# Routing as single interleaved steps, x1 computed from gathered rows, six chunks of tokens, early expert blocks in two stages

### Which function is being tuned?

```python
def _L0_attn_ref(x, w_norm, W_in, lambda_log, W_out):
    x_norm = _rmsnorm(x, w_norm)
    gate_a, gate_r, v = jnp.split(jnp.einsum('btd,de->bte', x_norm, W_in), 3, axis=-1)
    a, r, v = sigmoid(gate_a), sigmoid(gate_r), gelu(v)
    u = (1.0 - a) * (r * v) * sigmoid(lambda_log)
    # scan over t:  h = a[t] * h + u[t];  ys[t] = h
    return x + jnp.einsum('bte,ed->btd', y, W_out)

def _L0_ffn_ref(x, w1, w2, router_w):            # E = 8, TOPK = 2, INTER = 256
    probs = softmax(x @ router_w.T)
    topk_w, sel = jax.lax.top_k(probs, TOPK)
    combine = (one_hot(sel, E) * topk_w[..., None]).sum(axis=1)
    h = jnp.einsum('td,eid->tei', x, w1)
    y = h[..., INTER:] * silu(h[..., :INTER])
    return jnp.einsum('tei,ehi,te->th', y, w2, combine)

x = _layernorm(x + _L0_attn_ref(x, ...))         # x1 below
x = _layernorm(x + _L0_ffn_ref(x, ...))
```

### Which lines change?

- Six chunks of 2, 3, 3, 3, 3 and 2 groups. Early blocks in two stages: 5 blocks after three chunks (32 tiles), 12 more after four chunks (44 tiles), 17 in all (34 evaluations).
- x1 isn't computed before the scatter. The row that is scattered is the sum before the norm (in place in `rows`, which takes the room of `x_in`) with scale and shift behind it; ScalarE normalises each block after it was gathered (`x1`), ahead of its transpose.
- Each step of the routing, formerly a chain of linked VectorE instructions within one part, is a part of its own in the timetable, with steps of other work between.
- 15 of 16 gate decays go from VectorE to ScalarE. A table load of Gelu stands at ScalarE's start.
- 20 matmuls of constant ones at TensorE's start and 20 more (`warm`) at places of the timetable.
- Late evaluations use four banks for hidden rows instead of three.
- The timetable is new throughout.

```diff
-CHUNK_GROUPS = (2, 4, 4, 4, 2)
+CHUNK_GROUPS = (2, 3, 3, 3, 3, 2)
...
-EARLY_CHUNKS = 3
-EARLY_TILES = FIRST_TILE[EARLY_CHUNKS]
-EARLY = max(EARLY_TILES - (CLASSES - 1), 0)
+STAGES = ((3, 5), (4, 17))
+STAGE_FIRST = [0] + [blocks for _, blocks in STAGES]
+EARLY_CHUNKS = STAGES[-1][0]
+EARLY = STAGES[-1][1]
...
-ROW = TOKEN_AT + 1
+SCALE_AT = TOKEN_AT + 1
+SHIFT_AT = TOKEN_AT + 2
+ROW = TOKEN_AT + 3
...
-DECAY_ACT = ()
+DECAY_ACT = tuple(range(1,16))
...
-H_RING = 3
-LATE_H = ("h0", "h1", "h2")
-LATE_TURNS = ("x", "p")
+H_RING = 4
+LATE_H = ("h0", "h1", "h2", "p")
+LATE_TURNS = ("x", "q")
+WARM_UP = 20
...
     "up": (
-        2559, 2580, 2599, 2642, 2683, 2714, 2818, 2850, 2891, 2940, 2993, 3033, 3092, 3120, 3250, 3278, 3306,
+        2280, 2344, 2373, 2448, 2475, 2502, 2529, 2556, 2583, 2643, 2672, 2702, 2729, 2761, 2788, 2847, 2878,
...
             def load_rows(b):
-                if b == 0:
-                    for k in range(EARLY_CHUNKS):
-                        sp_once.wait_ge(scattered[k], 16 * (FIRST_TILE[k + 1] - FIRST_TILE[k]))
-                    sp_once.wait_ge(early_rows_known, 1)
-                    sp_once.wait_ge(w_turned, W_TURNS)
+                stage = stage_of(b)
+                for k in range(STAGES[stage][0]):
+                    sp_once.wait_ge(scattered[k], 16 * (FIRST_TILE[k + 1] - FIRST_TILE[k]))
+                sp_once.wait_ge(early_rows_known, stage + 1)
+                sp_once.wait_ge(w_turned, W_TURNS)
...
             def scatter(i):
...
-                if i % TPG == 0:
-                    gp_once.wait_ge(x1_ready, i // TPG + 1)
+                gp_once.wait_ge(z_ready, 2 * (i // TPG + 1))
+                gp_once.wait_ge(ln_ready, batch_of(LN_BATCHES, i // TPG) + 1)
                 gp.indirect_dma_start(sorted_rows, bass.IndirectOffsetOnAxis(ap=slot_i[:, i:i + 1], axis=0),
-                                      x1_row[:].bitcast(I32)[:, i % ROW_RING, :], None).then_inc(scattered[k], 16)
+                                      rows_i[:, i, :], None).then_inc(scattered[k], 16)
...
+            def warm(_):
+                nc.tensor.matmul(banks["u"][:].rearrange("p (i c) -> p i c", c=P), ones[:], for_each(ones[:], 4), start=True,
+                                 stop=True)
+
+            pe_once.wait_ge(ones_ready, 1)
+            for _ in range(WARM_UP):
+                warm(_)
             pe_once.wait_ge(ident_ready, 1)
...
             def turn_rows(b):
-                if b < EARLY:
-                    pe_once.wait_ge(early_loaded[b % LOAD_RING], 16 * (b // LOAD_RING + 1))
-                else:
-                    n = b - EARLY
-                    pe_once.wait_ge(xr_ready[n % GATHER_RING], 16 * (n // GATHER_RING + 1))
+                pe_once.wait_ge(x1_ready, b + 1)
...
+            nc.scalar.activation(gelu_of_half[:], half[:], ACT.Gelu).then_inc(gelu_loaded, 1)
...
-            def x1(g):
-                act_once.wait_ge(ln_ready, batch_of(LN_BATCHES, g) + 1)
-                if g * TPG >= ROW_RING:
-                    k = chunk_of(g - ROW_RING // TPG)
-                    act_once.wait_ge(scattered[k], 16 * (FIRST_TILE[k + 1] - FIRST_TILE[k]))
-                for j in range(TPG):
-                    i = g * TPG + j
-                    last = nc.scalar.activation(x1_row[:, i % ROW_RING, 0:D], z[:, i, :], ACT.Identity,
-                                                bias=shift[:, i:i + 1], scale=rstd[:, i:i + 1])
-                last.then_inc(x1_ready, 1)
+            def x1(b):
+                if b < EARLY:
+                    act_once.wait_ge(early_loaded[b % LOAD_RING], 16 * (b // LOAD_RING + 1))
+                else:
+                    n = b - EARLY
+                    act_once.wait_ge(xr_ready[n % GATHER_RING], 16 * (n // GATHER_RING + 1))
+                nc.scalar.activation(xr[:, b, 0:D], xr[:, b, 0:D], ACT.Identity, bias=xr[:, b, SHIFT_AT:SHIFT_AT + 1],
+                                     scale=xr[:, b, SCALE_AT:SCALE_AT + 1]).then_inc(x1_ready, 1)
...
-            def find_top(k, r, values):
-
+            def top_1(k):
                 t, n = chunk_tiles(k)
-                a = tied[:, 0:n, :]
-                link(nc.vector.tensor_reduce(top[:, r, t], values, AX.X, ALU.max))
-                link(nc.vector.tensor_tensor(a, values, over(top[:, r, t], E), ALU.is_equal))
-                link(nc.vector.tensor_tensor(a, a, for_each(power[:], n), ALU.mult))
-                link(nc.vector.tensor_reduce(pick_key[:, r, t], a, AX.X, ALU.max))
+                dve_once.wait_ge(logits_summed, k + 1)
+                step("top_1", k, nc.vector.tensor_reduce(top[:, 0, t], logits[:, k % 2, 0:n, :], AX.X, ALU.max))
+
+            def tie_1(k):
+                t, n = chunk_tiles(k)
+                after("top_1", k)
+                step("tie_1", k, nc.vector.tensor_tensor(tied[:, 0, 0:n, :], logits[:, k % 2, 0:n, :], over(top[:, 0, t], E),
+                                                         ALU.is_equal))
```

More of the change, by code:

```diff
@@ new lines @@
+    "copy_weights": (
+        764, 1337, 1374, 1454, 1491, 1600, 1669, 1698, 1768, 1819, 1872, 1910
+    ),
+    "scatter": (
[4 rows of a table added]
+    ),
+    "class_experts": (
+        512,
+    ),
+    "read_logits": (
+        352, 736, 1100, 1335, 1959, 2431
+    ),
+    "sum_logits": (
+        473, 917, 1316, 1711, 2171, 2461
+    ),
+    "top_1": (
+        509, 932, 1331, 1718, 2187, 2467
+    ),
+    "tie_1": (
+        536, 948, 1338, 1724, 2214, 2472
+    ),
+    "key_1": (
+        551, 975, 1352, 1734, 2220, 2478
+    ),
@@ new lines @@
+    "pick_1": (
+        569, 994, 1358, 1740, 2226, 2488
+    ),
+    "first": (
+        584, 1009, 1364, 1746, 2232, 2495
+    ),
+    "gap": (
+        599, 1028, 1373, 1752, 2241, 2518
+    ),
+    "exp_shift": (
+        604, 1158, 1714, 1798, 2524, 2575
+    ),
+    "exps": (
+        610, 1171, 1724, 1829, 2543, 2738
+    ),
+    "others": (
+        601, 1025, 1370, 1756, 2238, 2505
+    ),
+    "top_2": (
+        607, 1032, 1377, 1763, 2245, 2516
+    ),
+    "tie_2": (
+        622, 1059, 1392, 1769, 2255, 2521
+    ),
@@ new lines @@
+    "key_2": (
+        648, 1082, 1414, 1783, 2261, 2549
+    ),
+    "pick_2": (
+        653, 1097, 1441, 1790, 2267, 2556
+    ),
+    "both_key": (
+        659, 1104, 1467, 1796, 2277, 2561
+    ),
+    "hot": (
+        663, 1112, 1472, 1802, 2283, 2584
+    ),
+    "second": (
+        660, 1121, 1457, 1810, 2273, 2571
+    ),
+    "mark_second": (
+        669, 1154, 1469, 1816, 2279, 2603
+    ),
+    "sum_exps": (
+        651, 1227, 1766, 1840, 2581, 2866
+    ),
+    "exp_inv": (
+        656, 1233, 1773, 1846, 2590, 2880
+    ),
@@ new lines @@
+    "weigh": (
+        679, 1230, 1759, 1837, 2578, 2772
+    ),
+    "rank": (
+        672, 1124, 1512, 1813, 2298, 2601
+    ),
+    "class_end": (
+        715, 1173, 1560, 1860, 2350, 2635
+    ),
+    "hot_slots": (
+        730, 1187, 1564, 1867, 2359, 2640
+    ),
+    "sum_slots": (
+        739, 1218, 1579, 1878, 2370, 2658
+    ),
+    "slots": (
+        769, 1235, 1597, 1956, 2392, 2668
+    ),
+    "weights": (
+        688, 1238, 1787, 1850, 2600, 2898
+    ),
+    "e_count": (
+        1573, 1865
+    ),
@@ new lines @@
+    "e_full": (
+        1577, 1875
+    ),
+    "e_avail": (
+        1595, 1886
+    ),
+    "e_end": (
+        1600, 1900
+    ),
+    "e_jump": (
+        1602, 1902
+    ),
+    "e_gone": (
+        1604, 1907
+    ),
+    "e_steps": (
+        1611, 1962
+    ),
+    "e_sum": (
+        1618, 1973
+    ),
+    "e_place": (
+        1626, 1985
+    ),
+    "early_rows": (
+        1684, 2010
+    ),
+    "e_first": (
+        1650, 1991
+    ),
+    "e_second": (
+        1666, 1992
+    ),
@@ new lines @@
+    "e_pe": (
+        1682, 1997
+    ),
+    "early_tables": (
+        1681, 2008
+    ),
+    "e_start": (
+        1609, 1905
+    ),
+    "e_room": (
+        1616, 1915
+    ),
+    "e_used": (
+        1623, 1929
+    ),
+    "taken": (
+        1634, 1989
+    ),
+    "late_place": (
+        1652, 2011
+    ),
+    "d_taken": (
+        1648, 1994
+    ),
+    "late_jump": (
+        1709, 1999
+    ),
+    "l_count": (
+        2646,
+    ),
+    "l_rest": (
+        2656,
+    ),
+    "l_ends": (
+        2670,
+    ),
@@ new lines @@
+    "l_starts": (
+        2686,
+    ),
+    "l_jump": (
+        2664,
+    ),
+    "r_gone": (
+        2696, 2869, 2954, 3021
+    ),
+    "r_steps": (
+        2757, 2901, 2974, 3034
+    ),
+    "r_sum": (
+        2775, 2919, 3001, 3046
+    ),
+    "rows": (
+        2783, 2937, 3019, 3060
+    ),
+    "p_some": (
+        2666,
+    ),
+    "p_after": (
+        2674,
+    ),
+    "p_meets": (
+        2694,
+    ),
+    "p_expert": (
+        2702,
+    ),
+    "p_present": (
+        2723,
+    ),
@@ L177 @@
+    "find_present": (
+        2734,
+    ),
+    "late_prefix": (
+        2747,
+    ),
+    "n_before": (
+        2756,
+    ),
+    "n_eval": (
+        2781,
+    ),
```

(135 more changed lines are left out.)

674 lines of the change are left out of this document (358 added, 316 removed), and 182 rows, old and new, of the table TIMETABLE.

### What does the profiler show before the change?

How to read it: one execution, slowest core, us unless ns; L and a number is a source line. 1 busy time by engine, 2 the same in 40 slices (tenths; PEclk the granted TensorE clock), 3 DMA queues, 4 the chain that set the end, 5 groups by cost and what they waited for, 6 DMA issues and landing times.

```text
span 392.7 us, 8603 instructions
## 1 busy us (share of the span) xinstructions
PE 338.0 (86%) x2488; PEld 292.7 (75%) x2488; DVE 284.8 (73%) x906; ACT 262.3 (67%) x692; POOL 249.7 (64%) x379
## 2 busy tenths in 40 slices
PE   0877997999498688859999999999999999999950
PEld 0364665666264287649899999999999999999940
DVE  4588897997967777896755455676868686777870
ACT  1428887888868779934667767776676676666610
POOL 6607789278887838775877777774616253362772
PEclk9988999999889989998999999999999999999995
DMA  7990010011101022211121212110000001010110
GB/s 206 293 278 2 15 43 1 2 45 38 37 29 59 30 65 66 74 53 43 48 58 56 58 55 57 45 58 29 33 22 29 29 22 36 7 49 3 55 40 13
DMA packets 18764, 21.40 MB, mean 54 GB/s; under 512 B 3688, under 2 KB 14832, under 8 KB 18720
## 3 DMA queue, kind: packets, MB, share of 16 engines
q0 software_dynamic: 5728, 12.33, 9.9%
q1 hardware_dynamic: 12992, 8.53, 8.2%
HBM read 12.13 MB, written 8.72 MB: 53 GB/s over the span
## 4 chain that ended last, share of the span: by engine, by line
PE 55%; POOL 20%; DVE 9%; issue 7%; ACT 4%; DMA 1%; SPq 1%; POOLq 0%; DVEq 0%; ACTq 0%
PE ps_h L1099 32%; POOL sorted_rows L902 11%; PE ps_u L1108 10%; PE ps_t L1108 6%; POOL out L929 3%; POOL rstd L876 2%; ACT x_row L1194 2%; PE ps_p L971 1%; DVE xr L1647 1%; PE ps_h L971 1%; PE ps_t L962 1%; DMA x_in<-in_L_attn_x 1%; PE ps_q L1010 1%; PE ps_x L984 1%; POOL rms_inv L854 1%
## 5 line engine op out<-in xcount | busy, mean ns | idle before, releaser
L1099 PE MATMUL ps_h<-x_in,w_up 128*128 (+1 forms) x1240 | 167.0, 278 | 0.6 <-issue 0.3
L1099 PEld LDWEIGHTS ps_h<-x_in,w_up 128*128 128x128 f32 x1240 | 153.1, 194 | 1.9 <-issue 0.9
L1238 ACT COPY w_up<-w_t 128x512 f32 x155 | 95.3, 616 | 32.7 <-PE ps_h L1099 31.4
L902 POOL DMA_INDIRECT sorted_rows<-x_row,slot_i x64 | 69.0, 1078 | 32.1 <-issue 18.2
L1248 ACT ACTIVATE silu<-ps_h 128x256 f32<-128x256 f32 x155 | 59.3, 383 | 40.0 <-PE ps_h L1099 40.0
L929 POOL DMA_INDIRECT out<-fin,xr x64 | 63.0, 984 | 25.1 <-issue 13.9
L1620 DVE TENSOR_TENSOR y<-silu,ps_h 128x256 f32<-128x256 f32 x155 | 63.8, 416 | 12.8 <-ACT silu L1248 8.6
L1108 PE MATMUL ps_u<-w_t,y 128*128 x368 | 58.7, 282 | 6.7 <-DVE xr L1647 6.5
L1647 DVE SCALAR_TENSOR_TENSOR xr<-ps_u,xr 128x128 f32 (+1 forms) x92 | 32.3, 351 | 40.0 <-PE ps_u L1108 35.3
L916 POOL DMA_INDIRECT xr<-sorted_rows,row_i x51 | 48.8, 956 | 17.8 <-issue 15.2
L1108 PEld LDWEIGHTS ps_u<-w_t,y 128*128 128x128 f32 x368 | 49.1, 194 | 9.1 <-issue 8.7
(11 more groups left out here) (213 smaller groups left out, 486.7 us busy)
## 6 DMA issues: line engine op xcount, KB each, us to landing
x_in<-in_L_attn_x SPq DMA_DIRECT2D x16, 256.0 KB, 5.3
xr<-in_L_ffn_w SPq DMA_DIRECT2D x1, 1024.0 KB, 14.0
sorted_rows<-x_row,slot_i POOLq DMA_INDIRECT x64, 2.4
out<-fin,xr POOLq DMA_INDIRECT x64, 2.2
xr<-sorted_rows SPq DMA_DIRECT2D x13, 69.0 KB, 1.8
xr<-sorted_rows,row_i POOLq DMA_INDIRECT x51, 2.5
w_in_raw<-in_L_attn_W_in SPq DMA_DIRECT2D x1, 192.0 KB, 2.7
w_out_raw<-in_L_attn_W_out SPq DMA_DIRECT2D x1, 64.0 KB
```

The source lines that it names most:

```text
L902: gp.indirect_dma_start(sorted_rows, bass.IndirectOffsetOnAxis(ap=slot_i[:, i:i + 1], axis=0), x1_row[:].bitcast(I32)[:, i % ROW_RING, :], ...
L1099: last = nc.tensor.matmul(to[:, j * P:(j + 1) * P], w_up[:, m % H_RING, j * P:(j + 1) * P], xt_flat[:, bass.ds(at, D)], start=True, stop=True)
L1238: nc.scalar.copy(w_up[:, m % H_RING, :], w_t[:, bass.ds(at, 2 * INTER)]).then_inc(w_up_ready, 1)
```

### How long did it take before?

| | before |
|---|---|
| time, median of 3 | 394.15 us (393.48 to 395.74) |
| time of the profiled execution | 394.78 us |
| its span | 392.7 us |
| PE busy | 338.0 us (86%) |
| PEld busy | 292.7 us (75%) |
| DVE busy | 284.8 us (73%) |
| ACT busy | 262.3 us (67%) |
| POOL busy | 249.7 us (64%) |

### Did it help?

The kernel now needs 4.7% less time.

| | before | after |
|---|---|---|
| time, median | 394.94 us (393.48 to 395.83) | 376.37 us (374.76 to 377.22) |
| ratio to before, 95% interval | | 0.9528 (0.948 to 0.9577) |
| span of the profiled execution | 392.7 us | 375.1 us |
| PE busy | 338.0 us | 339.0 us |
| DVE busy | 284.8 us | 270.9 us |

The kernel became 18.6 us faster. In the two traces that is 392.7 - 375.1 = 17.6 us.

A forecast was written before the change was run, and what follows sets the result against it. TensorE was taken to set the end, full from 180.00 us, so gain had to come mainly from idle time ahead: 394 - 17 + 3 - 5 = 375, shaded by 2 us to 373 us, between 362 and 386.

The forecast's parts named there:

- nothing can be gained inside its late stretch: From 180.00 to 378.00 us TensorE is busy for 197.04 of 198.00 us; starting anything sooner inside can't shorten it.
- The 2 us that the forecast took off for fewer gaps: At late tables: 2 us shaded off the summed 375 us for fewer gaps, giving 373 us.
- 17 us of idle time saved: TensorE's idle time ahead of 180.00 us: 13 us from the earlier expert start plus 4 us from the hole.
- Experts 13 us earlier: First expert matmul near 129 instead of 142.3 us: 10 us by 8 scatters fewer, 2 to 4 by x1, decays, routing.
- the forecast's chain: Waits before the first expert matmul at 142.3 us: scatters 1.27 us apart and x1 activations the scatter waited for.
- Half of the 8.1 us hole closed: TensorE's idle time from 142.3 us over the next 37.7 us: 34 early evaluations instead of 26 should save 4 us.
- 5 us from a better-kept clock: TensorE's clock, 0.94 in the first stretch and 0.91 in the second: keeping it better may give back 5 us.
- 3 us of cost for x1 and the constants: Added: 2 us for x1 activations between gather and transpose, 1 us for warm-up matmuls that run during real work.
- The other side: x1 activations and decays hold up ScalarE's weight copies; 155 evaluations wait some 0.15 us more each: 397 us; slower 0.07.

### Why was the prediction right, and where it missed?

The forecast was 373 us from 394, with a range of 362 to 386. The kernel took 376.37 us against 394.94 us, ratio 0.9528 (0.948 to 0.9577).

**The main cause.** TensorE's expert matmuls start 13.6 us earlier (the first at 128.7 us instead of 142.3) and then run with hardly a gap (226.4 us from the first to the last matmul of the hidden rows, the experts' first layer, instead of 233.8). Since TensorE is full from there on, both go straight to the end; 3.4 us are lost again at the close of the kernel: 13.6 + 7.4 - 3.4 = 17.6 us in the traces. With the early blocks opened in one stage after 44 tiles instead of first after 32, the kernel took 393.7 us, and nearly the whole gain was gone. With the routing steps as uninterrupted chains it took 400.08 us, with x1 back ahead of the scatter 382.75 us. So the gain needs all three in this order of instructions; what each would give in the kernel before was tried for one chain only, and gave nothing.

- **TensorE sets the end, and nothing can be gained inside its late stretch: right.** It is busy for 177.03 of 178.00 us late in the kernel after, 197.04 of 198.00 before. The 2 us that the forecast took off for fewer gaps there did not come: it is idle for 1.0 us in both.
- **17 us of idle time saved: too much.** TensorE's busy time is 339.0 us against 338.0, but 13.5 us of it are the 40 matmuls of constants. The others took some 325.5 us, 12.5 us less. Up to its last matmul TensorE was without such work for 32.4 us instead of 40.7, 8.3 us less (the split is good to about 2 us, as neighbouring matmuls overlap). So about half of the gain is shorter matmuls. The better granted clock explains 6.8 us of that (below), the rest isn't broken down.
- **Experts 13 us earlier, 10 by eight scatters fewer and 2 to 4 by x1, decays and routing steps: right in size (13.6), incomplete in what sets the start.** The scatters hold: the first block is loaded at 123.24 us instead of 137.48, and with one early stage after 44 tiles the load came 15.5 us later for 12 scatters more (15.2 us at 1.27 us each) and the experts 14.4 us later. But the forecast's chain ended at the scatters. TensorE also has to finish the front work that stands ahead in its order. With x1 back ahead of the scatter, each group 3 us ahead of its first scatter in ScalarE's order, the experts started 5.4 us later, though the first block was loaded at the same time. With all routing steps as uninterrupted chains they started 9.0 us later, for a load only 2.7 us later. Without the constants, in an execution with a clock of 0.89 instead of 0.96 up to 128.7 us, they started 6.0 us later at the same load. The single losses sum to far more than 13.6: by these runs load and front work end almost together, and either one being late is enough.
- **Half of the 8.1 us hole closed by more early evaluations (34 instead of 26): wrong in the cause, low in size.** Of the 8.1 us idle from 142.3 to 180.0 us 0.3 us are left, and the stretch of the experts is 7.4 us shorter. (In it the granted clock rose too, from 0.91 to 1.00 up to 180 us, and against that 7.5 us of front work instead of 3.8 stand behind the first expert matmul.) The forecast looked at how many evaluations cover the routing, and not at what stood ahead of them in VectorE's queue. In the kernel before TensorE waited 4.7 us for one add that stood behind 12 VectorE instructions of row numbers. With the 34 evaluations left in place and only that chain put back, the kernel took 384.98 us, ratio 0.9703: TensorE waited 4.26 us again, its next matmuls ran at a granted clock of 0.50 (eight in 1.91 us instead of 1.06), and the experts' stretch grew by 8.3 us. So 34 evaluations don't hide the chain; whether 26 would do with the chain interleaved was not tried. Cutting this chain in three pieces in the kernel before, however, gained nothing (398.19 us, ratio 1.0056, 0.9997 to 1.0116): the longest wait fell to 1.8 us, and more short ones came. How much finer steps in the whole routing would give there stays open.
- **5 us from a better-kept clock, on top: near in size, but counted twice.** The clock did get better. In the kernel before the granted clock was 0.94 for 142.3 us and 0.91 for 37.7 us, a loss of 0.06 x 142.3 + 0.09 x 37.7 = 11.9 us of full clock; after, it was 0.96 for 128.7 us and 1.00 from there on, 5.1 us. Those 6.8 us are part of the earlier start and of the shorter stretch, not a gain beside them. The forecast counted 13 + 4 + 2 + 5 = 24 us of gain where the traces show 13.6 + 7.4 = 21.0; that is most of the 3 us by which the time was higher than forecast. Without the clock's share it is 14.2 us where the forecast had 19. Without the 40 matmuls of constants three of four executions had a mean clock of 0.942 to 0.946 and took 381.80 to 385.04 us, and one had 0.972 and took 376.55 us (with them: 0.962 to 0.970 in all four). That suggests that they keep the clock up in most executions and doesn't show it.
- **3 us of cost for x1 and the constants: right in size by chance.** The x1 activations on gathered rows (64 of 494 ns, 31.1 us) cost TensorE next to nothing: in the late stretch it is idle for 1.0 us in all, as before, and with two thirds of them done ahead of the experts the experts' stretch was 228.0 us, not shorter than 226.4. What the kernel after lost is 3.4 us behind the last matmul of the hidden rows (20.0 us instead of 16.6), nearly all of it in a drain of GpSimd at the close, which the forecast didn't have.
- **The other side (397 us, by ScalarE's fixed order delaying each of 155 evaluations by 0.15 us) did not come.** ScalarE's order can hold TensorE up, though in another way: with x1 ahead of the scatter at a place where ScalarE then waited 5.2 us for GpSimd's root, TensorE waited 7.2 us in the first part, the experts started at 144.4 us and the kernel took 397.18 us. That this is near 397 us is chance.

The decays on ScalarE, the fourth bank for hidden rows and the table load at the start were not tried by themselves.

### What carries over to other kernels?

Where one engine is full from some point to the end, the time of the kernel is the start of that stretch plus its holes: look at what the first instruction of the stretch needs, and cut the number of serial steps to it (here scatters at 1.27 us each) by starting on a smaller portion. Then look at what else the full engine must finish first in its own order. In a fixed order of instructions look for long runs on a side engine between two instructions that the full engine waits for (here 12 instructions and 6 us; pieces of 2 us still left a wait of 1.8 us), and count the clock that TensorE loses behind such a wait as well (here 4.3 us of wait and 2.8 us of slower matmuls). A gain in clock shows up inside the shorter stretches, so it is not to be added to them. Filler matmuls hide it in the busy time, so take them out of it first. And parts tuned to one order shouldn't be priced by taking one out, without saying that the rest of the order was left as it was.

### What was not expected of the hardware?

The close of the kernel is longer. SyncE's last wait by the profile is 4.5 us before and 7.8 us after, and it is put down to TensorE's sequencer, which was long done. The other engines' entries on that line show GpSimd's drain, before and then after:

```profile
L473 POOLq DRAIN  x1: 7947/7947/7947, 384.6 to 384.6; - x1
```

```profile
L649 POOLq DRAIN  x1: 12223/12223/12223, 362.6 to 362.6; - x1
```

Its last store is issued at 385.66 us and 364.73 us, so the drain ends 6.9 and 10.1 us behind the start of the last store. The wait is 7.8 us in every variant of the kernel after, without the constant matmuls too, and 4.5 us in the kernel before with split row numbers. The difference is 3.3 us, nearly all of what the kernel after lost at its end. What makes the drain longer wasn't found.

Also, a gate decay (512 wide) takes ScalarE 721 ns and VectorE 442 ns, so its move added 10.8 us to ScalarE for 6.6 us taken from VectorE.
